# Routing of query chunks 1 to 3 placed inside the expert loop of a decoder layer

## What was changed

The phase "route" is gone. `phase_experts` does its work: chunk 0 is routed ahead of the first expert block, chunk c+1 during the experts of chunk c. The products, the gates and the transposed weights pass through the ring of two banks as items `prod`, `gate` and `turn`, each at a set place in `order`; the 14 steps of the choice on VectorE (now whole rows of 512 elements and not two halves) follow one by one behind `second` items; the exponent has its place on ScalarE between gelus. `stack` holds two chunks and not four, so its memset is half as large, and `th`, `tl` and `gsb` have one buffer. The sync engine issues the stack transfers and the gate stores between the loads of gate rows. The expert weights are staged in `hid`, and the first block waits for their split. The steps themselves compute what they did.

```diff
@@ -1294,217 +1294,6 @@
-def phase_route(nc, io, keep):
...
     order, combined, extras = [], 0, []
+    per_chunk = halves // NC
+
+    def route(c):
+
+        return {(0, 1): [("prod", c * KD)], (1, 1): [("prod", c * KD + 1)], (3, 1): [("gate", c)], (4, 1): [("expd", c)],
+                (CHAIN // 2 + 6, 1): [("turn", c)]}
+
+    order += [("prod", 0), ("prod", 1), ("gate", 0), ("expd", 0)]
+    order += [("chain", (0, s)) for s in range(CHAIN)]
     for j in range(blocks + lag):
         if j < blocks:
             order.append(("first", j))
+        if j == 2:
+            order.append(("turn", 0))
         if j < lag:
             continue
+        given = (j - lag) // 2
+        c, t = given // per_chunk, given % per_chunk // 2
         if (j - lag) % 4 == 0:
-            given = (j - lag) // 2
-            order += [("second", given), ("second", given + 1)]
+            for n in range(2):
+                order.append(("second", given + n))
+                step = 2 * (t - 5) + n
+                if c + 1 < NC and 0 <= step < CHAIN:
+                    order.append(("chain", (c + 1, step)))
             if given + 2 >= 8 * (combined + 1) + 4:
                 extras.append(("combine", combined))
                 combined += 1
@@ -1528,11 +1333,16 @@
                     extras += [("out", b) for b in range(combined - 4, combined)]
         elif (j - lag) % 4 == 2 and extras:
             order.append(extras.pop(0))
+        elif c + 1 < NC:
+            order += route(c + 1).get((t, (j - lag) % 4), [])
     assert 8 * (combined + 1) == halves
     extras.append(("combine", combined))
     return order + extras + [("out", b) for b in range(combined - 3, combined + 1)]
 
 
+CHAIN = 14
...
+        stack = ph.sb("stack", [W1ROWS, 2 * KD, 4, CH], F32R)
+        th, tl = ph.sb("th", [P, KD, CH], F32R), ph.sb("tl", [P, KD, CH], F32R)
+        gsb, bias = ph.sb("gsb", [P, CH]), ph.sb("bias", [P, D])
+        row = {n: ph.sb(n, [P, G, NE]) for n in ("shifted", "expd", "eq", "cand", "first", "rest", "second", "chosen", "wgt")}
+        col = {n: ph.sb(n, [P, G]) for n in ("max", "sum", "rsum", "top", "pick")}
+        staged = hid[:, :, :].rearrange("p u t -> p (u t)")
+        w1f = staged[0:W1ROWS, 0:NE * EI]
+        wof = staged[:, NE * EI:NE * EI + KD * D].rearrange("p (k d) -> p k d", k=KD)
...
+            def stack_heads(c):
+                sp.wait_ge(ring_read, ring["prod", (c + 1) * KD - 1] + 1)
+                if c >= 2:
+                    sp.wait_ge(a_ready, (c - 1) * BLPC)
+                for rows, src in enumerate((th, tl, th)):
+                    for h in range(4):
+                        sp.dma_start(stack[rows * FD:(rows + 1) * FD, (c % 2) * KD:(c % 2 + 1) * KD, h, :].bitcast(F32),
+                                     src[h * FD:(h + 1) * FD, :, :].bitcast(F32)).then_inc(stacked[c % 2], 16)
+
+            def store_gates(c):
+                sp.wait_ge(ring_read, ring["turn", c] + 1)
+                sp.dma_start(io["gates"][c], gsb[:, :]).then_inc(gates_out, 16)
...
+            stack_heads(0)
+            store_gates(0)
             for n in range(NHALF // WB):
                 i = n * WB
                 rq, r, q, g, h = place(i)
+                c = i // HPC
+                if i % HPC == 2 * WB and c + 1 < NC:
+                    stack_heads(c + 1)
+                if i % HPC == HPC - WB and c + 1 < NC:
+                    store_gates(c + 1)
+                if i % HPC == 0:
+                    sp.wait_ge(gates_out, 16 * (c + 1))
                 if i >= WS:
...
+            pool.memset(stack[96:W1ROWS, :, :, :].rearrange("p r h t -> p (r h t)").bitcast(F32), 1.0).then_inc(ones_set, 1)
+            flat = "p e i -> p (e i)"
+            pool.wait_ge(ones_set, 1)
+            pool.wait_ge(ffn_split, 2)
+            pool.tensor_tensor(w1[64:97, :, :].rearrange(flat), w1f[64:97, :], w1[64:97, :, :].rearrange(flat),
+                               ALU.subtract).then_inc(ffn_split, 1)
+            pool.wait_ge(ffn_split, 3)
+            pool.tensor_tensor(wol[:, :, :], wof, woh[:, :, :], ALU.subtract).then_inc(ffn_split, 1)
+            for b in range(NB):
+                pool.tensor_tensor(x2[:, b, :], x2[:, b, :], bias[:, :], ALU.add).then_inc(x_added, 1)
...
+            def product(n, bank):
+                k = n % KD
+                feat, own = slice(k * P, (k + 1) * P), tokens(n // KD)
+                return split_product(pe, banks[:, bank, :], [(wh[:, j, feat], wl[:, j, feat], nh[:, j, own], nl[:, j, own])
+                                                             for j in range(KD)])
+
+            def gate(c, bank):
+                pe.wait_ge(ring_read, ring["prod", (c + 1) * KD - 1] + 1)
+                for b in range(BPC):
+                    for k in range(KD):
+                        tok, at_ = slice(b * P, (b + 1) * P), b * P + k * (HE // 2)
+                        last = split_product(pe, banks[:, bank, at_:at_ + HE // 2], [(th[:, k, tok], tl[:, k, tok], gh[:, :], gl[:, :])])
+                return last
+
+            def turn(c, bank):
+                pe.wait_ge(weighed, c + 1)
+                for b in range(BPC):
+                    last = pe.transpose(banks[:, bank, b * P:(b + 1) * P],
+                                        row["wgt"][:, b * FH:(b + 1) * FH, :].rearrange("p h e -> p (h e)"), ident[:, :])
+                return last
+
             def first(j):
+                c = j // BLPC
+                if j % BLPC == 0:
+                    pe.wait_ge(stacked[c % 2], STACKED * (c // 2 + 1))
+                    pe.wait_ge(ffn_split, 4)
+                    pe.wait_ge(ones_set, 1)
...
+            def high_part(n):
+                c, k = n // KD, n % KD
+                act.wait_ge(ring_ready, ring["prod", n] + 1)
+                if c >= 1:
+                    act.wait_ge(ring_ready, ring["gate", c - 1] + 1)
+                    act.wait_ge(stacked[(c - 1) % 2], STACKED * ((c - 1) // 2 + 1))
+                act.activation(th[:, k, :], banks[:, RING[ring["prod", n] % 2], :], ACT.Identity, bias=bcol[:, k:k + 1]).then_inc(th_done, 1)
+
+            def exponent(c):
+                act.wait_ge(ring_read, ring["gate", c] + 1)
+                act.activation(row["expd"][:, :, :], row["shifted"][:, :, :], ACT.Exp).then_inc(expd_done, 1)
+
+            behind = 2
+            for kind, what in order:
+                if kind == "first" and what >= behind:
+                    gelu(what - behind)
+                if kind == "prod":
+                    high_part(what)
+                if kind == "expd":
+                    exponent(what)
+                    if what == 0:
+                        act.wait_ge(ffn_in, 96)
+                        act.activation(w1[:, :, :].rearrange("p e i -> p (e i)"), w1f, ACT.Copy).then_inc(ffn_split, 1)
+                        act.activation(woh[:, :, :], wof, ACT.Copy).then_inc(ffn_split, 1)
+            for j in range(NBLK - behind, NBLK):
+                gelu(j)
...
+            def low_part(n, bank):
+                dve.wait_ge(th_done, n + 1)
+                k = n % KD
+                return dve.scalar_tensor_tensor(out=tl[:, k, :], in0=banks[:, bank, :], scalar=bcol[:, k:k + 1],
+                                                in1=th[:, k, :], op0=ALU.add, op1=ALU.subtract)
+
+            def shift(c, bank):
+                gates = banks[:, bank, :].rearrange("p (g e) -> p g e", e=NE)
+                chain.link(dve.tensor_reduce(group("max"), gates, AX.X, ALU.max))
+                return dve.tensor_tensor(whole("shifted"), gates, spread("max"), ALU.subtract)
+
+            def choose(c, s):
+
+                if s == 0:
+                    dve.wait_ge(ring_read, ring["gate", c] + 1)
+                    chain.then(dve.scalar_tensor_tensor(out=whole("cand"), in0=whole("shifted"), scalar=0.0, in1=indices,
+                                                        op0=ALU.is_equal, op1=ALU.mult))
+                    return
+                chain.wait()
+                if s == 1 or s == 7:
+                    chain.then(dve.tensor_reduce(group("pick"), whole("cand"), AX.X, ALU.max))
+                elif s == 2:
+                    chain.then(dve.tensor_tensor(whole("first"), whole("cand"), spread("pick"), ALU.is_equal))
+                elif s == 3:
+                    chain.then(dve.scalar_tensor_tensor(out=whole("rest"), in0=whole("first"), scalar=NEGBIG, in1=whole("shifted"),
+                                                        op0=ALU.mult, op1=ALU.add))
+                elif s == 4:
+                    chain.then(dve.tensor_reduce(group("top"), whole("rest"), AX.X, ALU.max))
+                elif s == 5:
+                    chain.then(dve.tensor_tensor(whole("eq"), whole("rest"), spread("top"), ALU.is_equal))
+                elif s == 6:
+                    chain.then(dve.tensor_tensor(whole("cand"), whole("eq"), indices, ALU.mult))
+                elif s == 8:
```

(130 more changed lines are left out.)

20 lines of the change are left out of this document (17 added, 3 removed).

## The program it belongs to

```python
h = x @ Wm + bm                                  # x is layer-normed, 2048 x 256
t = h.reshape(bs * L_ * H, HD)                   # 8 heads of 32: 16384 small tokens
w = jax.nn.softmax(t @ expert_emb, axis=-1)      # 16 experts
topw, topi = jax.lax.top_k(w, 2)
hmid = gelu(jnp.einsum('td,edi->tei', t, W1) + b1)   # 128 wide, every expert
eo = jnp.einsum('tei,eio->teo', hmid, W2) + b2
comb = (take(eo, topi) * topw).sum(axis=1)
out = comb.reshape(bs, L_, d) @ Wo + bo          # added to x
```

## Where the time went without the edit

| | before |
|---|---|
| median of 3 runs | 1215.03 us (1211.34 to 1215.83) |
| profiled execution | 1218.63 us, span 1216.8 us, mean granted clock 0.915 |
| PE busy | 1084.0 us (89%) |
| DVE busy | 783.6 us (64%) |
| ACT busy | 674.7 us (55%) |
| POOL busy | 261.3 us (21%) |
| route phase in the trace | 831.1 us to 905.0 us |
| experts in the trace | 905.0 us to the end, 256 gelu activations |
| granted clock, 842 to 905 us | 0.50 to 0.67 |
| granted clock, 920 to 1160 us | 1.00 |

### Its profile

How to read it: one execution, slowest core, us unless ns; L and a number is a source line. 1 busy time by engine, 2 the same in 40 slices (tenths; PEclk the granted TensorE clock), 3 DMA queues, 4 the chain that set the end, 5 groups by cost and what they waited for, 6 DMA issues and landing times. The chain is left out here.

```text
span 1216.8 us, 18378 instructions
## 1 busy us (share of the span) xinstructions
PE 1084.0 (89%) x6617; PEld 630.9 (52%) x6617; DVE 783.6 (64%) x1814; ACT 674.7 (55%) x828; POOL 261.3 (21%) x297
## 2 busy tenths in 40 slices
PE   6889999999999999864799999797549999999997
PEld 4654443444444344354699999695433344343443
DVE  5669898888888888259555565475953344344443
ACT  4641476667766677643233333223137888878884
POOL 0001010011111111344400000215503443444443
PEclk9876699999999999887799999896559999999998
DMA  3000000000000000041100000004455455546542
GB/s 106 1 9 1 1 1 1 2 2 2 2 1 2 1 3 2 2 137 57 46 0 0 0 0 0 11 1 114 99 128 124 105 115 126 125 104 147 113 105 69
DMA packets 24619, 56.71 MB, mean 47 GB/s; under 512 B 4990, under 2 KB 15870, under 8 KB 20350
## 3 DMA queue, kind: packets, MB, share of 16 engines
q1 hardware_dynamic: 24544, 55.74, 18.7%
HBM read 46.02 MB, written 3.15 MB: 40 GB/s over the span
## 5 line engine op out<-in xcount | busy, mean ns | idle before, releaser
L713 ACT ACTIVATE att_prob<-att_banks 128x1024 f32<-128x1024 f32 (+3 forms) x320 | 270.5, 897 | 166.7 <-PE att_banks L671 165.5
L1667 ACT ACTIVATE ffn_hid<-ffn_banks 128x1024 f32<-128x1024 f32 x256 | 243.0, 1028 | 52.0 <-PE ffn_banks L1620 52.0
L735 DVE TENSOR_REDUCE att_pmax<-att_banks 128x1 f32<-128x512 f32 x384 | 242.3, 683 | 26.8 <-PE att_banks L649 25.7
L649 PE MATMUL att_banks<-keep_kst,keep_qst 62*128 62x512 f32 (+3 forms) x640 | 219.3, 482 | 10.9 <-DVE att_pmax L739 3.6
L649 PEld LDWEIGHTS att_banks<-keep_kst,keep_qst 62*128 62x128 f32 x640 | 102.2, 198 | 178.6 <-DVE att_pmax L735 106.5
L1681 DVE SCALAR_TENSOR_TENSOR keep_v<-ffn_banks,keep_b,keep_attn 128x512 f32<-128x512 f32 x128 | 96.1, 751 | 147.6 <-PE ffn_banks L1628 128.1
L1611 POOL TENSOR_TENSOR keep_v<-keep_v 128x512 f32<-128x512 f32 x96 | 123.4, 1286 | 211.7 <-DVE keep_v L1681 207.1
L1620 PE MATMUL ffn_banks<-keep_stack,keep_w 98*128 98x512 f32 x512 | 154.1, 424 | 9.9 <-ACT ffn_hid L1667 6.7
L685 PE MATMUL att_banks<-att_prob,keep_vh 128*32 128x512 f32 (+3 forms) x1280 | 153.9, 555 | 0.1
L671 PE MATMUL att_banks<-keep_qst,keep_kst 64*128 64x512 f32 (+3 forms) x640 | 148.0, 404 | 5.5 <-ACT att_prob L713 5.4
L640 POOL TENSOR_SCALAR_AFFINE_SELECT att_prob<-att_prob 128x256 f32<-128x256 f32 x128 | 51.3, 406 | 459.1 <-ACT att_prob L713 457.8
(11 more groups left out here) (225 smaller groups left out, 1566.8 us busy)
## 6 DMA issues: line engine op xcount, KB each, us to landing
keep_attn<-scratch_gates SPq DMA_DIRECT2D x128, 256.0 KB, 4.7
keep_stack<-route_th SPq DMA_DIRECT2D x32, 128.0 KB, 2.4
keep_attn<-in_x SPq DMA_DIRECT2D x4, 512.0 KB, 7.7
keep_x<-in_x SPq DMA_DIRECT2D x4, 512.0 KB, 7.6
keep_stack<-route_tl SPq DMA_DIRECT2D x16, 128.0 KB, 2.3
out<-keep_x SPq DMA_DIRECT2D x4, 512.0 KB, 6.3
keep_wf<-in_ctx SPq DMA_DIRECT2D x1, 1664.0 KB, 7.2
keep_wf<-in_ctxT SPq DMA_DIRECT2D x1, 1602.0 KB, 9.9
```

The costliest lines, as they stand in the source:

```text
L649: return pe.matmul(banks[:, bank, 0:width], qst[rows, at(query(g, h, qb * P), P)], kst[rows, at(key(g, h, c * CH), width)], start=True, st ...
L713: act.activation(prob[:, k % plan.SLOTS, heads, off:CH], banks[:, 2 * pair:2 * pair + 2, off:CH], ACT.Exp, scale=SCALE).then_inc(exp_done, 1)
L735: return dve.tensor_reduce(out, banks[:, bank, 0:width], AX.X, ALU.max)
L1667: act.activation(hid[:, first:first + len(own), :], banks[:, A + UB * (j % AS):A + UB * (j % AS) + len(own), :], ACT.Gelu).then_inc(gelu_d ...
```

## On the chip

New time over old: 1.0053, so slower.

| | before | after |
|---|---|---|
| median of the timed runs | 1215.01 us | 1220.76 us |
| range, runs | 1211.04 to 1217.01, 6 | 1218.17 to 1223.01, 6 |
| span of the profiled execution | 1216.8 us | 1216.2 us |
| PE busy | 1084.0 us | 1079.4 us |
| DVE busy | 783.6 us | 776.8 us |

The ratio of after to before is 1.0053, with a 95% interval of 1.0031 to 1.0075: slower by half a per cent. The two profiled executions hide that, since the phases ahead of the change happened to take 4.55 us less in the second (the routing begins at 826.59 us and not at 831.14 us).

What follows compares the result with a forecast made beforehand. The prediction took TensorE and ScalarE to bound each other within the experts, so work added to either lengthens the period by nearly its full duration. 38 us gained less 30 us (about 10 a chunk) left 8 us: 1207 us, range 1192 to 1222.

Steps and rivals of the forecast that it cites:

- the gain at the start: Before the first weighing: only chunk 0's chain stands there, first weighing at about 875 us, not 913.42; 38 us gained.
- two products: Expert loop, each chunk: ScalarE waits for six matmuls (1.25 us at full clock), then copies for 0.69 us; about 2.3 us each.
- gates: Expert loop, each chunk: 24 gate matmuls on TensorE, 2.0 us at full clock, about 1.3 us of it exposed.
- exponent and table loads: ScalarE, each chunk: two table loads of 1.28 us and 0.75 us of exponent, less idle 0.59 us: 2.7 us.
- transposes: Expert loop, each chunk: the transposes expose 0.3 us.
- late gate rows and the chain of choices: Sync queue's twelve stack transfers and wait for turned gates ahead of gate rows; chain meets GpSimd's adds: 1 us or so.
- The bias adds: Chunk 0's chain before the first weighing: bias adds on GpSimd will slow some of fourteen steps; weights put at 863 us.
- the halving: Gate matmuls on TensorE: 24 taken as 3.9 us at half clock and 2.0 us at full.
- the share taken as hidden: Gate matmuls on TensorE: of 2.0 us at full clock, only about 1.3 us was taken as exposed.
- the way to the other side, strongest rival: Expert loop: late gate rows and GpSimd-slowed chain hold the two-bank ring; 16 us a chunk, about 1225 us; slower: 0.18.

## Review

### Why the forecast missed

The forecast was 8 us faster, from 38 us gained at the start less 10 us for each of three chunks routed under the experts. Measured: 5.75 us slower. The direction was wrong although the gain at the start was larger than forecast.

**The main cause.** Routing three chunks inside the expert loop gives back all that routing only one chunk ahead gains. TensorE and ScalarE wait for each other in that loop, so what is put on either is exposed, and two in-order lists, ScalarE's and the sync engine's, put ready work behind work that was not ready. With the routing of chunks 1 to 3 left out altogether the kernel took 1169.9 us, 43.5 us under before; with it in place 1220.8 us. The difference of 50 us (47 us in the traces, 15.7 us a chunk) is the price. The savings here are differences of ratios to the kernel before as measured beside each run, so they differ by up to 2 us from differences of the times; they are good to some 3.5 us, the one of both edits to 5 us. What one edit at a time took off the kernel after:

| changed or left out | time | saving |
|---|---|---|
| gelus put ahead of the copy of an unfinished product | 1209.2 us | 9.5 us |
| gate rows loaded ahead of the gate store and the stack transfers | 1209.6 us | 10.3 us |
| both | 1197.1 us | 23.4 us |
| the exponents of chunks 1 to 3 as plain copies, so no table loads | 1213.5 us | 7.8 us |
| five of six product matmuls and two of three gate matmuls left out | 1208.1 us | 11.3 us |

About 20 of the 50 us were queue order (23 by the run with both edits), and without them the same change is a gain: 1197 us against 1215. Routing three chunks then costs 26.5 us, 8.8 us a chunk, under the 10 us of the forecast. About 19 us are added durations (7.8 + 11.3), if these two add and cost the same in any order, which no run tested. The last 7 to 11 us were not divided further: the copies of the products, the exponent, the matmuls that were kept and part of the stretches at half clock are in them.

The traces of before and after divide the same price by place. Each number is how much longer the periods of four gelu blocks became at that place, in us, rounded:

| | forecast | under chunk 0 | under chunk 1 | under chunk 2 |
|---|---|---|---|---|
| two products | 4.6 | 5.6 | 5.0 | 5.0 |
| gates | 1.3 | 2.2 | 2.7 | 2.7 |
| exponent and table loads | 2.7 | 2.7 | 2.0 | 2.0 |
| the period behind it, at half clock | 0 | 1.7 | 0 | 1.7 |
| transposes | 0.3 | 0.5 | 0.5 | 0.5 |
| late gate rows and the chain of choices | 1 | 3.5 | 4.5 | 4.3 |
| sum | 9.9 | 16.2 | 14.6 | 16.1 |

**The start: 38 us forecast, 43 us measured.** Right in kind. The chain of chunk 0 was held by GpSimd, 4.52 us in one operation, as forecast; but the weights were ready 855.00 - 826.59 = 28.4 us after the start of the routing, where the forecast had 863 - 831 = 32 us. The bias adds slowed fewer steps than assumed.

**A product: 2.3 us forecast, 2.9 us measured, and 2.2 us where it shares its period with a `combine`.** The forecast saw that ScalarE waits for the product with gelu inputs ready. It made 1.25 us of the six matmuls at full clock, which take 1.38 us, and it took the wait for a property of the loop. It was one of the list: with each gelu ahead of the copy, the period fell from 7.24 to 5.29 us, 0.9 us above a plain one.

**The gates: 1.3 us exposed forecast, 2.2 us measured in one chunk** (a period of 6.60 us against 4.37 us) **and 2.7 us in two** (7.31 us against 4.62 us). Two steps failed, the halving and the share taken as hidden. The forecast took 24 matmuls at 3.9 us as half clock and made 2.0 us of them at full; they are 0.112 us apart at full clock, 2.7 us. Chunk 0 after the change shows them 0.213 us apart at half clock, 5.1 us; the 3.9 us read before (3.9 / 24 = 0.163 us apart) were a mixture of the two levels and not half clock throughout. And the 2.7 us were exposed in full or nearly so, not by two thirds.

**The exponent: 2.7 us forecast, 2.7 us measured in one chunk and 2.0 us in two.** About right. The loads and the exponent occupied 3.24 us, and leaving out the six loads alone saved 7.8 us, 2.6 us a chunk (5.8 us in all by the periods of the traces); the exponent by itself was not tried. The Trainium skill, page "ScalarE: Activation LUTs", section "What ACT_TABLE_LOAD costs", puts a switch at 1283 ns for the load and 1380 ns for a drain behind it. The trace agrees on the load (1.28 us) and shows no drain: the exponent starts at 893.08 us, 0.02 us behind a load that ends at 893.06. By the page six switches would be 16 us, an estimate from its figures; the measured 7.8 us decides.

**The sync queue and VectorE: "1 us or so more" forecast, 3.5 to 4.5 us measured at the end of each chunk.** This is the step that failed most, some 3 us a chunk. The forecast named the late rows as the way to the other side, but did not follow the queue: rows for the last two periods stand behind a store that waits for the turned gates, their load was issued at 939.90 us and used at 947.14 us, and the ring of two banks ran dry. TensorE also stood at half clock for 3.4, 6.8 and 3.4 us at these three stalls, which is up to 1.7, 3.4 and 1.7 us of their price (an estimate: the same period took 4.60 us at full clock and 6.29 us with 3.4 us at half clock). With the rows loaded earlier the stalls, and the half clock beside them, were gone. The other half of the step, the chain of choices slowed by GpSimd, did not happen: periods with two of its steps in them took 4.36 us, as plain ones do.

**The clock inside the loop: not in the forecast.** Besides the chunk ends, one period in each of two chunks ran at half clock and took 1.7 us more.

So no term was off by more than some 3.5 us a chunk, but nearly all were off the same way, and they are paid three times: 15.7 us a chunk and not 10. The net was the small difference of two large sums (38 and 30 forecast, 43 and 47 measured), and a range of 15 us either way only just reached the measured time, 1220.8 against 1222 us. The forecast's strongest rival, 16 us a chunk and about 1225 us, came close to the number, but partly by luck: of its two causes, late rows and a chain slowed by GpSimd, only the rows held, and they are 3.5 to 4.5 us a chunk, about 3 of the 6 us that it put on top of the forecast's 10. The rest came from the products, the gates and the clock, and the start gained 5 us more than it assumed.

### What to carry to other kernels

Before work is moved under a loop, find the loop's own limit: where two engines hold each other through a few buffers, an added microsecond on either is nearly a microsecond of the loop, times the number of chunks. Then write out, for each in-order list, what stands behind each new wait: a ready gelu behind an unfinished product and a load needed soon behind a store that must wait cost some 20 us here, and reordering two lists took the kernel from 1220.8 to 1197.1 us without a change to any computation. Work for an engine that is really idle is free: 14 chain steps a chunk on VectorE lengthened no period.

### What was not expected of the hardware

TensorE's granted clock left full speed (2.4 GHz) in short stretches inside the loop: 20.5 us at half clock (1.2 GHz) between 890 and 1200 us in the kernel after, none between 914.8 and 1204.9 us before, and none between 890 and 1160 us with the routing of chunks 1 to 3 left out. At the ends of the chunks they followed the stalls for gate rows: 13.7 us, each stretch beginning during an idle time of TensorE of 2.1 to 2.6 us or within 1.1 us of its end, and none there in the two kernels whose rows were loaded earlier. Others, in the middle of a chunk near the gates and the exponent, stayed in those kernels too (13.7 us with the rows mended, 10.2 us with the products mended as well); what sets them off was not isolated. A stretch of 3.4 us cost about 1.7 us. These are single executions. A matmul of 64 columns with its own 128-column weights took 0.112 us at full clock, hardly less than one of 256 columns with such weights (0.12 us apart), so the 24 gate matmuls are priced by their number and not by their columns.
